# Two groups of 16 sequences instead of nine small ones, with rows sent to their expert's block while the sequences come

**Profiler page.** How to read it: one execution, slowest core, us unless ns; L and a number is a source line. 1 busy time by engine, 2 the same in 40 slices (tenths; PEclk the granted TensorE clock), 3 DMA queues, 4 the chain that set the end, 5 groups by cost and what they waited for, 6 DMA issues and landing times.

```text
span 2791.0 us, 48716 instructions
## 1 busy us (share of the span) xinstructions
PE 1744.6 (63%) x13146; PEld 1365.5 (49%) x13146; DVE 1512.6 (54%) x6153; ACT 614.8 (22%) x1394; POOL 1852.1 (66%) x1940
## 2 busy tenths in 40 slices
PE   4665657777677676657665766666665655564650
PEld 3444445556555555445554555545554444443440
DVE  5546555556576665566556665566664324434332
ACT  1221212233222222212222222222221111111110
POOL 6235776555777777777777777777777773777206
PEclk8777768888888887877887887778785666766565
DMA  6201137767777776667675776667677786777662
GB/s 259 113 23 36 51 88 210 206 195 199 215 217 213 208 214 196 190 179 212 195 207 158 217 205 194 187 179 211 186 223 221 225 232 191 227 226 204 192 175 59
DMA packets 632258, 511.90 MB, mean 183 GB/s; under 512 B 65329, under 2 KB 598578, under 8 KB 629426
## 3 DMA queue, kind: packets, MB, share of 16 engines
q1 hardware_dynamic: 570546, 382.84, 47.0%
q0 software_dynamic: 61440, 125.95, 16.2%
HBM read 340.76 MB, written 167.77 MB: 182 GB/s over the span
## 4 chain that ended last, share of the span: by engine, by line
POOL 42%; issue 18%; SPq 16%; PE 10%; DVE 7%; DMA 4%; DVEq 1%; ACT 0%; POOLq 0%; ACTq 0%
POOL x_dram L452 18%; POOL y_got L463 16%; POOL gath L439 8%; SPq L373 7%; SPq L374 6%; DMA x_rows<-x_dram 4%; PE ps_u L970 2%; SPq L367 2%; PE ps_x L833 1%; PE ps_b L871 1%; SPq L384 1%; PE ps_y L980 1%; DVE res L789 1%; PE ps_e L935 1%; DVE xn L649 1%
## 5 line engine op out<-in xcount | busy, mean ns | idle before, releaser
L452 POOL DMA_INDIRECT x_dram<-xn,idx x768 | 749.4, 976 | 375.8 <-issue 231.1
L463 POOL DMA_INDIRECT y_got<-y_dram,idx x768 | 729.9, 950 | 355.4 <-issue 232.3
L833 PE MATMUL ps_x<-ident,x_rows 128*128 128x128 f32 x1344 | 284.5, 350 | 683.5 <-DMA x_rows<-x_dram 455.8
L833 PEld LDWEIGHTS ps_x<-ident,x_rows 128*128 128x128 f32 x1344 | 196.5, 177 | 792.8 <-DMA x_rows<-x_dram 498.4
L970 PE MATMUL ps_u<-x_cols,w_exp 128*64 128x128 f32 x5376 | 512.8, 352 | 0.2 <-DVE hid L802 0.2
L439 POOL DMA_INDIRECT gath<-emb,ids x384 | 366.6, 955 | 192.1 <-issue 115.7
L970 PEld LDWEIGHTS ps_u<-x_cols,w_exp 128*64 128x64 f32 x5376 | 404.9, 179 | 81.5 <-issue 81.5
L497 ACT ACTIVATE gated<-ps_u 128x256 f32<-128x256 f32 x336 | 129.1, 384 | 1318.4 <-PE ps_u L970 1295.5
L798 DVE COPY x_cols<-ps_x 128x512 f32<-128x512 f32 x336 | 231.2, 688 | 326.1 <-PE ps_x L833 323.3
L789 DVE SCALAR_TENSOR_TENSOR res<-y_got,weight,res 128x128 f32<-128x128 f32 x768 | 270.4, 352 | 241.4 <-DMA y_got<-y_dram,idx 179.3
L980 PE MATMUL ps_y<-w_exp,hid 64*128 64x128 f32 x2688 | 307.9, 360 | 2.8 <-DVE hid L802 2.8
(11 more groups left out here) (150 smaller groups left out, 1975.3 us busy)
## 6 DMA issues: line engine op xcount, KB each, us to landing
w_exp<-experts SPq DMA_DIRECT2D x1344, 128.0 KB
x_rows<-x_dram SPq DMA_DIRECT2D x336, 256.0 KB
y_dram<-y_rows SPq DMA_DIRECT2D x336, 256.0 KB
x_dram<-y_rows SPq DMA_DIRECT2D x2, 10240.0 KB, 45.1
x_dram<-xn,idx POOLq DMA_INDIRECT x768
y_got<-y_dram,idx POOLq DMA_INDIRECT x768
out<-res SPq DMA_DIRECT2D x32, 256.0 KB, 3.2
gath<-emb,ids POOLq DMA_INDIRECT x384
```

The lines of the kernel that those rows point to most:

```text
L452: pool.indirect_dma_start(x_dram[g % 2], bass.IndirectOffsetOnAxis(ap=idx[:, s, c, k:k + 1], axis=0), xn2[:, s % XN_RING, c, :], None).the ...
L463: pool.indirect_dma_start(y_got[:, r % YG_RING, k, :], None, y_dram[g % 2][0:QUADS[g] * QUAD * P, :], bass.IndirectOffsetOnAxis(ap=idx[:, ...
L833: last = pe.transpose(chunk(dst, c), part, ident[:, :])
```

**Old kernel.**

- time, median of 3 runs: 2787.79 us (2783.99 to 2792.69)
- the profiled execution: its time / its span: 2792.83 us / 2791.0 us
- busy: TensorE, VectorE, ScalarE, GpSimd: 1744.6, 1512.6, 614.8, 1852.1 us
- mean granted TensorE clock: 0.761
- DMA: 511.90 MB, mean 183 GB/s
- the chain that ended last: GpSimd 42%, issue 18%, SyncE's queue 16%, TensorE 10%, VectorE 7%, DMA 4%

**Computes.**

```python
combined = concat([_ngram_embed(byte_sequence, t, n) for t, n in zip(tables, (2, 3, 4))])
h = einsum('bsk,dk->bsd', combined, proj_w) + proj_b
h = h + _L0_attn_ref(_layernorm(h), ...)      # (q k^T * decay weights) v, projected

# _L0_ffn_ref, on xf = layernorm(h) as rows of 128
scores = xf @ w_gate.T                                      # 64 experts
top_vals, top_idx = jax.lax.top_k(scores, 6)
expert_weights = jax.nn.softmax(top_vals, axis=-1)
comb = zeros(scores.shape).at[arange(T)[:, None], top_idx].set(expert_weights)
x1 = silu(einsum('td,eid->tei', xf, w1)); x3 = einsum('td,eid->tei', xf, w3)   # inner width 64
y = einsum('tei,eid->ted', x1 * x3, w2)
routed = einsum('ted,te->td', y, comb)
shared = silu(xf @ w_sg.T) * (xf @ w_su.T) @ w_sd.T
h = h + routed + shared
```

**Change tried.** The groups become two of 16 sequences, 112 quads each, 224 in all. The blocks of an expert are given out sequence by sequence: `lay_out` runs for each sequence, fills the room that is left in the expert's last block (`room`, `end_row`) and then takes fresh blocks, and the owner of every block is summed up over the 16 sequences. So sequence s is sent in round s + 2. The sum of shared expert and residual no longer stays in SBUF until the group's results come: it is written to `out` in DRAM and read back into `acc` before the summing. Both `x_dram` buffers are zeroed as before, now 29.4 MB each (before 10.5 MB): the first at the start, the second in eight pieces in rounds 3 to 10. SyncE reads the four block owners of a quad with one helper call.

By the new plan, rounds 2 to 18 have a front and a sending; 19 to 30 have 9 quads besides, 31 has 4; 32 to 34 have no quads, sendings in 32 and 33, and one fetch each; 35 to 43 have 12 quads and one fetch each, 44 has 4 quads and a fetch; 45 to 63 have one fetch each and nothing else. It has 64 rounds (and 3 to drain).

```diff
-GROUPS = (4, 4, 4, 4, 4, 4, 4, 2, 2)
+GROUPS = (16, 16)
-XN_RING, RES_RING, YG_RING = 8, 16, 8
+XN_RING, RANK_RING, RES_RING, ACC_RING, YG_RING = 4, 2, 2, 4, 8
-PER_ROUND = 10
-LAYOUTS = 3
+PER_ROUND, PER_ROUND_LATE = 9, 12
+LAYOUTS = 2
+ZERO_BLOCKS, ZERO_COLS = 56, 2 * QUAD * P
+ZERO_PIECES = MAX_BLOCKS // ZERO_BLOCKS
...
+        d = [t - 2] if 0 <= t - 2 < SEQS else []
         q = []
-        while len(q) < PER_ROUND and next_q < QUAD0[-1]:
+        got = next_c
+        while len(q) < (PER_ROUND if t < SEQS + 2 else PER_ROUND_LATE) and next_q < QUAD0[-1]:
             g = max(k for k in range(len(GROUPS)) if QUAD0[k] <= next_q)
-            if sent <= LAST_OF[g] or (g >= 2 and got <= LAST_OF[g - 2]):
+            if t < LAST_OF[g] + 4 or (g >= 2 and got <= LAST_OF[g - 2]):
                 break
...
-        if next_c < SEQS and ticks >= QUAD0[GROUP_OF[next_c] + 1]:
+        if next_c < SEQS and done_q[-1] >= QUAD0[GROUP_OF[next_c] + 1]:
             c = [next_c]
...
@@ SyncE @@
+            for piece in range(ZERO_PIECES):
+                clear(0, piece)
...
-                for j in range(QUAD):
-                    e = sp.value_load(owner_row[0:1, g % LAYOUTS, n * QUAD + j:n * QUAD + j + 1], min_val=0, max_val=EXPERTS - 1)
+                _, owners = nc.values_load_multi_w_load_instructions(
+                    owner_row[0:1, g % LAYOUTS, n * QUAD:(n + 1) * QUAD], engines=[mybir.EngineType.SP],
+                    min_val=0, max_val=EXPERTS - 1)
+                for j, e in enumerate(owners):
                     sp.dma_start(w_exp[:, q % W_RING, j, :], experts[bass.ds(e, 1), :, :].rearrange("e p n -> p (e n)")
                                  ).then_inc(s_w_load[q % W_RING], 16)
...
+                    if slot == 1 and 0 <= t - 2 < SEQS:
+                        s = t - 2
+                        sp.wait_ge(s_res, s + 1)
+                        sp.dma_start(out[s, :, :, :], res[:, s % RES_RING, :, :]).then_inc(s_spill[s % RES_RING], 16)
+                    if slot == 4 and 0 <= t - 3 < ZERO_PIECES:
+                        clear(1, t - 3)
+                    if slot == 3:
+                        for s in combine[t]:
+                            sp.wait_ge(s_spill[s % RES_RING], 16 * (s // RES_RING + 1))
...
+                            sp.dma_start(acc[:, s % ACC_RING, :, :], out[s, :, :, :]).then_inc(s_back[s % ACC_RING], 16)
@@ VectorE: lay_out(s), now for every sequence; find_places(s); find_weights(s, c) @@
+                dve.scalar_tensor_tensor(out=count_i[:, :], in0=ps_e[:, CHUNKS * EXPERTS:(CHUNKS + 1) * EXPERTS],
+                                         scalar=float(P - 1), in1=room[:, :], op0=ALU.add, op1=ALU.subtract
+                                         ).then_inc(s_laid, 1)
+                dve.tensor_scalar(room_code[:, :], room[:, :], CODE, None, ALU.add)
+                dve.tensor_tensor(old_row[:, :], end_row[:, :], room[:, :], ALU.subtract)
...
+                dve.tensor_scalar(fresh_i[:, :], count_i[:, :], 7, None, ALU.arith_shift_right)
+                dve.tensor_scalar(left_i[:, :], count_i[:, :], P - 1, None, ALU.bitwise_and)
...
+                dve.tensor_tensor_scan(upto[:, :], ones_e[:, :], fresh[:, :], given[:, 0:1], ALU.mult, ALU.add)
...
+                dve.tensor_tensor(in_new[:, :, :], ranked, room_code[:, None, :].to_broadcast(shape), ALU.is_ge)
+                dve.tensor_tensor(place[:, :, :], ranked, old_row[:, None, :].to_broadcast(shape), ALU.add)
...
+                dve.tensor_tensor(in_new[:, :, :], in_new[:, :, :], step_row[:, None, :].to_broadcast(shape), ALU.mult)
...
+                dve.tensor_tensor(place[:, :, :], place[:, :, :], in_new[:, :, :], ALU.add)
...
+            def find_weights(s, c):
+                for k in range(TOP_K):
+                    dve.scalar_tensor_tensor(out=spent[:, c, k, :], in0=place[:, c, :], scalar=place8[:, c, k:k + 1],
+                                             in1=comb[:, s % RANK_RING, c, :], op0=ALU.is_equal, op1=ALU.mult,
+                                             accum_out=weight[:, s, c, k:k + 1])
...
+                    if slot % 2 == 1:
+                        for s in dispatch[t]:
+                            find_weights(s, slot // 2)
...
-                    for g in range(len(GROUPS)):
-                        if slot == SLOTS - 1 and b == LAST_OF[g]:
-                            lay_out(g)
+                    if slot == SLOTS - 1 and 0 <= b < SEQS:
+                        lay_out(b)
```

More of the change, by code:

```diff
@@ L43 @@
 SLOTS = 8
-XN_RING, RES_RING, YG_RING = 8, 16, 8
+XN_RING, RANK_RING, RES_RING, ACC_RING, YG_RING = 4, 2, 2, 4, 8
 X_RING, W_RING, Y_RING = 3, 4, 4
-PER_ROUND = 10
-LAYOUTS = 3
+PER_ROUND, PER_ROUND_LATE = 9, 12
+LAYOUTS = 2
+ZERO_BLOCKS, ZERO_COLS = 56, 2 * QUAD * P
+ZERO_PIECES = MAX_BLOCKS // ZERO_BLOCKS
 def rounds():
     dispatch, quads, combine = [], [], []
-    next_d, next_q, next_c = 0, 0, 0
+    next_q, next_c = 0, 0
+    done_q = [0, 0]
     t = 0
     while next_c < SEQS:
[L56 to L61, removed]
+        d = [t - 2] if 0 <= t - 2 < SEQS else []
         q = []
-        while len(q) < PER_ROUND and next_q < QUAD0[-1]:
+        got = next_c
+        while len(q) < (PER_ROUND if t < SEQS + 2 else PER_ROUND_LATE) and next_q < QUAD0[-1]:
             g = max(k for k in range(len(GROUPS)) if QUAD0[k] <= next_q)
-            if sent <= LAST_OF[g] or (g >= 2 and got <= LAST_OF[g - 2]):
+            if t < LAST_OF[g] + 4 or (g >= 2 and got <= LAST_OF[g - 2]):
                 break
@@ L69, in rounds @@
         c = []
-        if next_c < SEQS and ticks >= QUAD0[GROUP_OF[next_c] + 1]:
+        if next_c < SEQS and done_q[-1] >= QUAD0[GROUP_OF[next_c] + 1]:
             c = [next_c]
-        next_d += len(d)
+        done_q.append(next_q)
         next_c += len(c)
@@ L143, in build @@
         res = sb("res", [P, RES_RING, CHUNKS, P])
+        acc = sb("acc", [P, ACC_RING, CHUNKS, P])
         logits = sb("logits", [P, CHUNKS, EXPERTS])
@@ L151, in build @@
         seen16 = sb("seen16", [P, CHUNKS + 1, EXPERTS], F16)
-        comb = sb("comb", [P, XN_RING, CHUNKS, EXPERTS])
-        rank = sb("rank", [P, XN_RING, CHUNKS, EXPERTS])
-        count_i = sb("count_i", [P, EXPERTS], I32)
-        nblocks = sb("nblocks", [P, EXPERTS])
-        upto = sb("upto", [P, 2, EXPERTS])
-        start_row = sb("start_row", [P, LAYOUTS, EXPERTS])
+        comb = sb("comb", [P, RANK_RING, CHUNKS, EXPERTS])
+        rank = sb("rank", [P, RANK_RING, CHUNKS, EXPERTS])
+        room = sb("room", [P, EXPERTS])
+        room_code = sb("room_code", [P, EXPERTS])
+        end_row = sb("end_row", [P, EXPERTS])
+        old_row = sb("old_row", [P, EXPERTS])
+        new_row = sb("new_row", [P, EXPERTS])
+        step_row = sb("step_row", [P, EXPERTS])
+        count_i = sb("count_i", [P, EXPERTS], I32)
+        fresh_i = sb("fresh_i", [P, EXPERTS], I32)
+        left_i = sb("left_i", [P, EXPERTS], I32)
+        fresh = sb("fresh", [P, EXPERTS])
+        upto = sb("upto", [P, EXPERTS])
+        fresh_end = sb("fresh_end", [P, EXPERTS])
+        given = sb("given", [P, 1])
+        ones_e = sb("ones_e", [P, EXPERTS])
         passed = sb("passed", [P, BLOCK_COLS, EXPERTS])
+        passed_n = sb("passed_n", [P, BLOCK_COLS])
         owner = sb("owner", [P, BLOCK_COLS])
+        owner_n = sb("owner_n", [P, BLOCK_COLS], I32)
         owner_i = sb("owner_i", [P, BLOCK_COLS], I32)
@@ L164, in build @@
         place = sb("place", [P, CHUNKS, EXPERTS])
+        in_new = sb("in_new", [P, CHUNKS, EXPERTS])
         place8 = sb("place8", [P, CHUNKS, 8])
@@ L221, in build @@
         s_zero = sem("s_zero")
-        s_zeroed = sem("s_zeroed")
+        s_zeroed = [sem(f"s_zeroed{par}") for par in range(2)]
         s_gath = [[sem(f"s_gath{par}{n}") for n in range(NGRAMS)] for par in range(2)]
@@ L258, in build @@
         s_mask = sem("s_mask")
-        s_rank_ps = sem("s_rank_ps")
         s_rank = sem("s_rank")
+        s_laid = sem("s_laid")
         s_count_ps = sem("s_count_ps")
@@ L277, in build @@
         s_y_got = [sem(f"s_y_got{b}") for b in range(YG_RING)]
+        s_spill = [sem(f"s_spill{b}") for b in range(RES_RING)]
+        s_back = [sem(f"s_back{b}") for b in range(ACC_RING)]
         s_sum = sem("s_sum")
         s_sum_chunk = sem("s_sum_chunk")
-        s_out = [sem(f"s_out{b}") for b in range(2)]
+        s_out = [sem(f"s_out{b}") for b in range(ACC_RING)]
         block = ctx.enter_context(nc.Block())
         dispatch, quads, combine = rounds()
[L285 to L288, removed]
+        ROUNDS = len(quads) + 3
+        dispatch += [[]] * 3
+        quads += [[]] * 3
+        combine += [[]] * 3
         last_quad = QUAD0[-1] - 1
@@ L322, in sent_all @@
         def sent_all(engine, g):
-            for s in range(FIRST[g], LAST_OF[g] + 1):
+            for s in range(max(FIRST[g], LAST_OF[g] + 1 - XN_RING), LAST_OF[g] + 1):
```

(117 more changed lines are left out.)

9 lines of the change are left out of this document (removed).

**Forecast.** GpSimd was taken to bound the kernel, its transfers kept but overlapped worse. Stretches ran to round 32 near 1,650 us, then 150 us, 595 us of quads and a 570 us tail: 2,965 us, 8 times in 10 between 2,860 and 3,080.

**Outcome.** The kernel now needs 3.6% more time.

The changed kernel takes 2889.82 us (median of 4 runs, 2882.32 to 2894.51) beside 2786.98 us for the kernel before on the same chip: a ratio of 1.0364, with a 95% interval of 1.0336 to 1.0392. It is slower by 3.6%. The profiled execution has a span of 2892.8 us.

A forecast was written before the change was run, and what follows sets the result against it.

The forecast's parts named there:

- hidden: Whole kernel: the 112 quads removed of 336 had run beneath GpSimd's transfers in most rounds, and every transfer stays.
- Round 2: Start of the changed kernel: round 2 should start near 95 us.
- Rounds 2 to 18: Rounds with front and sending: 45.5 us before, taken as 48 us each, so round 19 starts near 920 us.
- Some 3 us a round: Rounds with front and sending: layout and places on VectorE add a few us to 45.5 us, taken as 48.
- Rounds 19 to 30: Rounds with front, sending and 9 quads: 57 us each, where 10 quads took 64.5; round 32 near 1,650 us.
- from there to the second group's first quad: Rounds 32 to 34, GpSimd's alone: 61 + 61 + 30 = 150 us, from near 1,650 to 1,800 us.
- Its 112 quads: Second group's quads without fronts: about 5.3 us each instead of 6.1 through cheaper owner reading; 595 us, to 2,395.
- The tail: After the last quads: 19 sequences fetched with nothing beside them, 30 us each, 570 us.
- The other side: Strongest way to a faster kernel: 46 us in rounds 2 to 31, 4.6 us per quad without fronts; end at 2,725 us.

**Why the prediction was right.**

The prediction was 2,965 us, between 2,860 and 3,080, and 2889.82 us were measured (2786.98 before). It said that GpSimd bounds the kernel, that the change keeps all of its transfers, and that the new plan overlaps them worse with the rest. In what follows a round is a step of the static plan, a front is one sequence's embedding and attention, and a quad is four blocks of 128 rows with the product of each by its expert's weights.

**The main cause.** The time is GpSimd's 1,920 indirect transfers plus its waits, and two groups of 16 leave its transfers fewer things to run beside. No sequence can be fetched before all 112 quads of its group are done, so no round sends and fetches except two. GpSimd waits 259 us beside the second group's quads, and when they end at 2,331 us it still has 443 fetches to do alone, 562 us. The table takes GpSimd's waits, "issue" aside, from each profile's span:

| kernel | span, us | GpSimd's waits, us | the rest |
|---|---|---|---|
| before | 2791.0 | 351 | 2440 |
| before, 225 of 336 quads | 2593.8 | 152 | 2442 |
| before, one call for four owners | 2702.3 | 263 | 2439 |
| changed, four groups of 8 | 2681.4 | 245 | 2436 |
| changed, pairs of sequences fetched beside the quads | 2839.6 | 399 | 2440 |
| changed | 2892.8 | 461 | 2432 |
| changed, owners one by one | 2976.1 | 544 | 2432 |

The rest is the same within 10 us in seven kernels that differ by up to 112 quads. That the sum closes is bookkeeping, and shows only that the transfers cost the same in all of them; what the waits come from is shown by the runs that changed the plan. The change raised the waits by 461 - 351 = 110 us, and the span by 102. Item by item: fetches waited 259 us for the summing where they had waited 121 us for stores (+138), sendings 158 instead of 144 us for their places (+14), 36 us went to the first zeroing (+36), and the 75 us that embeddings had waited in the first rounds fell to nothing (-75), with sending from round 2 on; that makes 113, and the rest is small waits.

The 259 us are not a matter of the summing alone. With two sequences fetched in a round of quads that wait fell to 13.5 us, but GpSimd then came to the end of the first group and waited 185.7 us for the second group's last stores, and the kernel took 2839.55 us: 50 us less, still 54 above the kernel before.

**That the plan and not the added work costs.** The same code with four groups of 8 took 2683.76 us and the changed kernel 2889.82, with 256 quads against 224. Layout and placing for every sequence, the spill and the read back are in both; only the zeroing is larger with two groups, and GpSimd waits 36 us for it. The added work doesn't show in the front's rounds either: a round with a front and a sending takes 44.5 to 44.9 us, and took about 45.5 before.

**That the quads taken away were hidden.** The prediction said that the 112 quads had run beneath GpSimd's transfers. The kernel before with 111 quads fewer (their rows' results left out) was 187 us faster, 1.7 us for a quad that takes 6.1 where quads run without fronts. So "hidden" was right for seven tenths of their time, and the rest is a real gain in the old plan; how much of it the change keeps was not measured. The prediction priced the new plan from its own rounds and didn't need this number.

**The sum.** It was made of stretches, and each can be read in the trace. Round 2 was put at 95 us and came at 107. Rounds 2 to 18 were put at 48 us each, to end near 920, and took 763 / 17 = 44.9: round 19 came at 870. This is the term that was mis-sized most, 62 us over the stretch. Some 3 us a round had been added for VectorE's new work, and GpSimd had no wait there but "issue" and the 36 us for the zeroing, so that work hid; 9 us more came in where 95 + 17 x 48 = 911 was called 920. Rounds 19 to 30 were put at 57 us and took 58.0 (11 us more in all), and from there to the second group's first quad it was 186 us instead of 196. Its 112 quads were put at 5.3 us each and 595 us, and the copies of their results run from 1,751 to 2,331 us, 580 us, with the one call that reads four owners as the reason: with the owners read one by one the quads took 670 us and the kernel 97 us longer. The tail took 2,893 - 2,331 = 562 us (570). It was taken as 19 sequences; GpSimd had run ahead of the plan a little, as far as `y_got`'s buffers let it, and 443 transfers were left, 18.5 sequences. Together that is 72 us less than 2,965. Nearly every term was too high, so no two large errors cancelled to bring the time into the range.

**The other side.** The way to a faster kernel asked for 46 us in the rounds with 9 quads and 4.6 us for a quad without fronts. Neither came: 58.0 and 5.23 us. With pairs of sequences fetched beside the quads, DMA carried 241 GB/s and a quad took 597 / 111 = 5.4 us.

**What stays open.** What holds rounds 19 to 30 at 58 us, where GpSimd's 36 transfers need 46, wasn't isolated; GpSimd's 158 us of waiting for places lie there and in round 31. It isn't SyncE's queue (58.0 us also with the owners read one by one). In the 60 us from 1100 TensorE was busy for 46 us, VectorE for 42 and DMA for 72%, and TensorE leads the chain there; this points to the serial path between TensorE and VectorE and doesn't show it.

**What to carry to other kernels.**

When one engine has a fixed amount of work of its own, here 1,920 transfers at 1.25 to 1.28 us, write the time as that work plus its waits, and price a new plan by the waits alone: work taken from the other engines counts only where it shortened one. Fewer, larger groups save padding but move the first result of each group back; check what the bounding engine can do until then, and after the last group has ended. And look at the owner of the queue in the stretch that nothing else covers: one call for four registers was worth 82 us before and 97 us after. A balance of waits is no list of gains either: the wait for the summing was 259 us, and taking it away gave 50.

The Trainium skill has this case in Perfetto Trace Analysis, section What "DMA-bound" means: a kernel can be bound on the engine that issues the DMAs, and where that engine's track is solid DMA slices, what they show is the making of descriptors and not the moving of data. The trace agrees: in the last 548 us GpSimd issued a transfer each 1.27 us, busy for 0.95 of them, with DMA 27% busy at 70 GB/s.

**What the runs showed of the hardware that was not expected.**

- An indirect transfer of 128 rows costs GpSimd the same whatever DMA does beside it: in all seven kernels fetches took 946 to 950 ns and sendings 975 to 982 ns in the mean, with about 0.30 us of issue. Fetches alone in the changed kernel's tail, at 70 GB/s, took 408.34 / 432 = 945 ns, and beside quads at 254 GB/s (1751 to 2151 us, with pairs of sequences fetched) 294.36 / 311 = 947 ns.
- Four register reads in one call instead of one ahead of each load shorten the four issues from 3.60 to 1.88 us in SyncE's queue, although the number of loads is the same. Part of it only moves ahead of the first load: from the rows' load to the end of the last weights' issue 3.9 us remain of 4.8. The page counts 672 instructions fewer with the one call, 3 for each of 224 quads.
- DMA wasn't full at the 218 GB/s of the quads without fronts in the kernel before: with the one call the same stretch (2250 to 2500 us) of the kernel before ran at 246 GB/s and 250 / (360 / 8) = 5.6 us per quad instead of 6.1.
